# The experts' output bias: one fp32 matmul of 32 rows per tile, or one fp32r matmul of 96 rows

## The chip, the core and the metric

The kernel runs on one core of a Trainium2 chip. The metric is the device time of one execution in microseconds (us). The kernel before took 895.32, 897.18 and 899.4 us in three runs, a median of 897.18.

## What is computed

One transformer-like block over 3125 nodes of 256 features: a layer norm, a graph convolution over 53125 sorted edges, a linear-attention mixer, and then the part that matters here, a mixture of eight experts in which every node uses all eight with softmax weights:

```python
x = x + gnn(xn) + mix(xn)
# ffn on layernorm(x):
w = softmax(feat @ Wr + br)                        # nodes x 8
h = relu(bn1(einsum('bfd,edh->bfeh', x, W1) + b1))
h = relu(bn2(einsum('bfeh,ehk->bfek', h, W2) + b2))
y = einsum('bfeh,ehd->bfed', h, Wo) + bo           # bo: 8 x 256, the output bias
return einsum('bfed,fe->bfd', y, w)
```

The output bias can be taken out of the sum over experts: its share is `w @ bo`, a product that contracts over the 8 experts.

## The kernel before

Nodes are cut into 28 tiles of 112 and tiles into 7 groups of 4. A prologue (about the first 270 us) normalises, counts edges with one-hot matmuls, makes a gather table in DRAM, and runs the attention. Then come the groups, one loop body each (`group(g, prepare, ahead)`): TensorE (PE) works through the experts of group g, and between them prepares group q = g + 1: aggregation of gathered rows (`agg`, L1338, eight f16 matmuls for half a tile), the mixer's MLP (`mlp`, L1454 to L1456), projection (`project`, L1502 to L1504), transposes and routing. GpSimd (POOL) issues the gathers, eight per half tile into one of two buffers `G`; a buffer is refilled when PE has used it. The last group prepares nothing. Every engine has its own instruction stream, written out by hand, and runs it in order; semaphores tie them.

Nearly all of PE's fp32-like products are made of three fp32r products: an operand is split in a part rounded to fp32r (hi) and the remainder (lo), and hi*hi, hi*lo and lo*hi are added in PSUM. Each `three-term` layer is such a series: `layer1` L1411 to L1413 (448 columns a matmul), `layer2` L1425, L1426 and L1431, `layer3` L1443 to L1445 (256 columns).

The bias is done once per tile, four times a group:

- VectorE (DVE) makes the expert weights `wn` of the four tiles (`router_weights`, L1138), 112 x 32.
- PE transposes them into PSUM, in the bank half `MT` (`w_transpose`, L1521).
- DVE copies them to `wT`, 32 x 112 (`w_transposed`, L1142).
- PE multiplies `wT` with `bo4[:, t, :]` (`bias`, L1526) in plain fp32: 32 rows contracted, where `bo4` holds the eight bias rows of tile t and zeros for the other tiles. A PE instruction in fp32 shows in the trace as two records.
- DVE adds the product to the residual (`add_bias`, L1147, writes `xb`, which lies in `ags`); this frees the one PSUM area `MP` for the next bias.

In a group the four biases stand thus: transposed weights, layer 1 of expert 1, **bias 0**, layer 2 of expert 0, **bias 1**, an aggregation unit, **bias 2**, layer 1 of expert 2, **bias 3**, layer 2 of expert 1. On DVE `add_bias(2)` stands behind the two cuts that make lo parts for expert 1's first and expert 0's second layer (`cut_low`, L1069).

The bias rows are loaded by SyncE (SP, L288) in the prologue into a tile that POOL has zeroed (L373).

Of the kernel before, what the change touches and what calls it, by code (L numbers as in the profile page):

```python
# [20 lines left out]
N, D, E = 3125, 256, 53125  # L21
P = 112
NT = 28
NP = P * NT
TG = 4
# [3 lines left out]
EXP = 8  # L29
# [11 lines left out]
TB_SLOTS = 7  # L41
CONSTS = 16
WS = WIN // 128
# [13 lines left out]
def build(nc, x_d, edges_d, wffn_d, bn_d, wsm_d, col_d, row_d, bo_d, out_d):  # L57
    f32, f32r, f16, i32 = mybir.dt.float32, mybir.dt.float32r, mybir.dt.float16, mybir.dt.int32
    ACT = mybir.ActivationFunctionType
    ALU = mybir.AluOpType  # L60
    AX = mybir.AxisListType.X
# [9 lines left out]
    with ctx:  # L71
        def sb(name, shape, dt, where=ctx):
            return where.enter_context(nc.sbuf_tensor(name, shape, dt))
# [11 lines left out]
        ident = sb("ident", [128, 128], f32)  # L85
# [7 lines left out]
        cm = sb("cm", [128, 2], f32)  # L93
        bo4 = sb("bo4", [32, TG, D], f32)
        rd = sb("rd", [P, NT], f32)
# [14 lines left out]
        with ExitStack() as counting:  # L110
# [19 lines left out]
            vsum=[P, D], sq=[P, 512], s2=[P, 2, NH2], kvn=[P, 2, 514], xc=[P, 2, D], bsc=[P, NT], bbi=[P, NT],  # L130
            kvs=[128, 2, 128], kvt=[128, 2, 2, 128], rT=[128, 2, D], rb=[128, 2],
        )
        T = {}
# [24 lines left out]
        acc = sb("acc", [P, TG, D], f32)  # L158
# [10 lines left out]
        lg2 = sb("lg2", [P, TG, EXP], f32)  # L169
        mx = sb("mx", [P, TG], f32)  # L170
        sm = sb("sm", [P, TG], f32)
        wn = sb("wn", [P, TG, EXP], f32)
        wT = sb("wT", [TG * EXP, P], f32)
        whi = sb("whi", [128, EXP, 3, 2, D], f32r)
        with ExitStack() as raw:
# [13 lines left out]
        YP = [B[4][:P, 0:D], B[4][:P, D:2 * D], B[5][:P, 0:D], B[5][:P, D:2 * D]]  # L189
        AGG = B[6]  # L190
        MP = B[7][:P, 0:D]
# [12 lines left out]

            "wkv_ready wrest_hi wrest_lo w_hi w_lo bn_v bn_sd bn_ready rT_ps rT_sb wm_ps wm_hi wm_lo pro_over "

# [17 lines left out]
        def after(eng, name, value):  # L224

            if not isinstance(value, int) or value > 0:
                eng.wait_ge(S[name], value + 1 if name in FROM_ONE else value)
# [10 lines left out]
        def bc_in(ap, m):  # L238

            return ap.rearrange("p (n o) -> p n o", o=1).to_broadcast([ap.shape[0], ap.shape[1], m])  # L240
# [32 lines left out]
        def _(sp):  # L273
# [11 lines left out]

            sp.wait_ge(S["consts"], 1)
            for t in range(TG):
                sp.dma_start(bo4[EXP * t:EXP * t + EXP, t, :], bo_d).then_inc(S["bo_in"], 16)  # L288
            sp.dma_start(wst[:, :, :, :], wffn_d[:, 0, :, :, :]).then_inc(S["w_in0"], 16)
# [74 lines left out]
        def _(pool):  # L364
# [7 lines left out]

            pool.memset(bo4[:, :, :], 0.0).then_inc(S["consts"], 1)  # L373
            pool.memset(epsc[:, :], LN_EPS).then_inc(S["consts"], 1)
# [108 lines left out]
        def _(act):  # L483

            act.wait_ge(S["consts"], 2)
            for i in range(4):
# [10 lines left out]
            with act.Fori(0, NT) as t:  # L497
                act.activation(x_all[:, ds(t, 1), :], x_all[:, ds(t, 1), :], ACT.Identity,
                               bias=T["bbi"][:, ds(t, 1)], scale=T["bsc"][:, ds(t, 1)]).then_inc(S["base_mul"], 1)

            act.wait_ge(S["bn_v"], 1)
            act.activation(T["bntmp"][:, :, :, :], T["bntmp"][:, :, :, :], ACT.Sqrt).then_inc(S["bn_sd"], 1)
# [244 lines left out]
        def _(dve):  # L747
# [25 lines left out]
            def one_hots(c, k):  # L773
# [22 lines left out]
            row_stats(3)  # L796
            dve.wait_ge(S["consts"], 4)
            one_hots(0, 0)
# [14 lines left out]
                .then_inc(S["bsc_ready"], 1)  # L813

            dve.wait_ge(S["bn_in"], 16)
            bnv = T["bn"]
# [116 lines left out]
            def one_hot(t, half):  # L933

                if half == 0:
                    dve.wait_ge(S["win_in"], t * 16 + 16)
                    after(dve, "oh_ready", t * 2)
                    dve.tensor_scalar(dl[:, :], win[:, ds(t, 1), :, 1].rearrange("p o s -> p (o s)"),
                                      tbase[:, ds(t, 1)], None, ALU.subtract).then_inc(S["dl_ready"], 1)
                    dve.wait_ge(S["dl_ready"], t + 1)  # L940
                after(dve, "unit_done", t * 2 + (half - 1))
                dve.tensor_tensor(oh[:, half, :, :], iota_rep[:, :, :], bc_out(dl[:, half * US:half * US + US], P),
                                  ALU.is_equal).then_inc(S["oh_ready"], 1)
# [44 lines left out]
            for b in range(4):  # L988
                w = slice(32 * b, 32 * b + 32)
                ins = dve.tensor_tensor(T["kvs"][w, :, w], T["kvt"][w, 0, :, w], T["kvt"][w, 1, :, w], ALU.add)  # L990
            ins.then_inc(S["kvs_sb"], 1)
            one_hot(TG, 0)
            one_hot(TG, 1)
# [141 lines left out]
            def router_weights(q):  # L1135
                dve.wait_ge(S["r_sum"], q * 2 + 2)
                after(dve, "y_used", q * (EXP * TG))
                dve.tensor_tensor(wn[:, :, :], lg2[:, :, :], bc_in(sm[:, :], EXP), ALU.mult).then_inc(S["w_ready"], 1)  # L1138

            def w_transposed(g, last):  # L1140
                dve.wait_ge(S["mt_ps"], mt_count(g, W_AT - last) + 1)
                dve.tensor_copy(wT[:, :], MT[0:TG * EXP, 0:P]).then_inc(S["mt_lo"], 1)  # L1142

# [5 lines left out]
            def add_expert(g, e):  # L1149
                for t in range(TG):  # L1150
                    i = g * (EXP * TG) + (e * TG + t)
                    if t % 2 == 0:
                        after(dve, "y_ps", i + 2)
                    if e == 0:

                        dve.wait_ge(S["mp_free"], g * 8 + (t + 5))
                        dve.wait_ge(S["w_ready"], g + 1)
                        after(dve, "out_sent", g * 16)
                    else:
                        dve.wait_ge(S["y_used"], i - 3)  # L1160
                    dve.scalar_tensor_tensor(out=acc[:, t, :], in0=YP[t], scalar=wn[:, t, e:e + 1],  # L1161
                                             in1=xb[:, t, :] if e == 0 else acc[:, t, :],
                                             op0=ALU.mult, op1=ALU.add).then_inc(S["y_used"], 1)
# [92 lines left out]
        def _(pe):  # L1256
# [135 lines left out]
            pe.sem_inc(S["pro_over"], 1)  # L1392
            pe.wait_ge(S["bo_in"], 16 * TG)
            pe.wait_ge(S["bn_ready"], 1)
# [123 lines left out]
            def w_transpose(g, last):  # L1518
                pe.wait_ge(S["w_ready"], g + 1)
                small_bank(mt_count(g, W_AT - last), g * 8 + 4)  # L1520
                pe.transpose(MT[0:TG * EXP, 0:P], wn[:, :, :].rearrange("p t e -> p (t e)"), ident[:P, :P])\  # L1521
                    .then_inc(S["mt_ps"], 1)

            def bias(g, t, last):
                small_bank(mt_count(g, W_AT - last) + 1, g * 8 + (4 + t))
                pe.matmul(MP, wT[:, :], bo4[:, t, :], start=True, stop=True).then_inc(S["mp_ps"], 1)  # L1526

# [99 lines left out]
```

## Time and profile before

| what | us |
|---|---|
| three runs | 895.32, 897.18, 899.4 |
| span of the profiled execution | 898.4 |
| PE busy in it | 799.9 |
| DVE busy | 520.8 |
| ScalarE (ACT) busy | 448.4 |
| POOL busy | 518.6 |

The profile gives the profiled execution's span, from its first instruction to its last; it has no other time of its own beside the three runs. Matmuls are pipelined: a row's duration is longer than the distance to the next row's start, and it is the distances between starts that add up to PE's time.

### The profile page before, as it was taken

How to read it: one execution, taken by the hardware profiler on the slowest of the kernel's cores; microseconds unless marked ns; L12 is line 12 of the kernel's file. 1: busy time of each engine (PE TensorE's matmuls, PEld its weight loads, DVE VectorE, ACT ScalarE, POOL GpSimd, SP SyncE). 2: the span in 40 equal slices, each digit the busy share in tenths (PEclk: the TensorE clock that was granted, in tenths of full speed). 3: DMA queues.
4: the chain of work that ended last, by engine and by line, in shares of the span. 5: the costliest groups of instructions: out<-in, count | busy, mean ns of one | idle time of the engine just before them, and what ended most of it. 6: DMA issues, size and time to landing. Idle time of an engine off the chain costs nothing.

```text
span 898.4 us, 15106 instructions
## 1 busy us (share of the span) xinstructions
PE 799.9 (89%) x4724; PEld 724.4 (81%) x4724; DVE 520.8 (58%) x1091; ACT 448.4 (50%) x746; POOL 518.6 (58%) x527
## 2 busy tenths in 40 slices
PE   0739199996659999999999999999999999998996
PEld 0739167775648999899989998999999998987995
DVE  4896857774474556455655555455455554554453
ACT  2820734541475645555555555555555555454552
POOL 4370467667637677767767776676777777400000
PEclk9999999997869999999999999999999999999998
DMA  9640455555854333533343334433533333200000
GB/s 231 215 143 1 122 166 169 163 159 176 269 182 124 102 105 106 151 109 105 104 144 114 104 109 137 114 102 100 155 104 109 108 109 99 81 1 22 1 1 21
DMA packets 54276, 104.05 MB, mean 116 GB/s; under 512 B 13767, under 2 KB 36839, under 8 KB 54116
## 3 DMA queue, kind: packets, MB, share of 16 engines
q0 software_dynamic: 23520, 65.17, 25.8%
q1 hardware_dynamic: 25684, 26.54, 9.9%
q10 hardware_dynamic: 5040, 11.93, 3.6%
q8 instruction: 17, 0.28, 0.1%
q14 instruction: 15, 0.12, 0.0%
HBM read 84.32 MB, written 19.28 MB: 115 GB/s over the span
## 4 chain that ended last, share of the span: by engine, by line
PE 82%; DVE 6%; DMA 4%; issue 3%; POOL 2%; ACT 1%; SPq 1%; DVEq 0%; POOLq 0%; ACTq 0%; PEldq 0%
PE bank L1338 11%; PE bank L1443 6%; PE bank L1444 6%; PE bank L1445 6%; PE bank L1411 5%; PE bank L1425 5%; PE bank L1412 5%; PE bank L1413 5%; PE bank L1431 5%; PE bank L1426 5%; PE bank L1261 5%; DMA x_all<-x_in 2%; PE bank L1526 2%; POOL G L418 2%; DVE oneB L779 2%
## 5 line engine op out<-in xcount | busy, mean ns | idle before, releaser
L418 POOL DMA_INDIRECT G<-table_d,idx x448 | 466.0, 1040 | 184.1 <-issue 148.0
L617 ACT ACTIVATE t<-bank,bnbi,bnsc 128x448 f32<-128x448 f32 x224 | 156.1, 722 | 160.5 <-PE bank L1431 81.8
L1069 DVE TENSOR_TENSOR h<-t,h 128x896 fp32r<-128x896 f32 x112 | 121.8, 1092 | 192.0 <-ACT h L627 192.0
L627 ACT ACTIVATE h<-t 128x896 fp32r<-128x896 f32 x112 | 105.6, 949 | 68.0 <-PE bank L1445 67.7
L1443 PE MATMUL bank<-whi,h 128*112 128x256 f32 x448 | 130.4, 291 | 3.8 <-DVE acc L1161 3.8
L1444 PE MATMUL bank<-wlo,h 128*112 128x256 f32 x448 | 129.2, 288 | 0.0
L1445 PE MATMUL bank<-whi,h 128*112 128x256 f32 x448 | 129.0, 288 | 0.0
L1338 PE MATMUL bank<-G,oh 128*112 128x512 f16 x448 | 114.8, 400 | 4.6 <-DMA G<-table_d,idx 4.6
L1338 PEld LDWEIGHTS bank<-G,oh 128*112 128x112 f16 x448 | 100.7, 283 | 8.4 <-DMA G<-table_d,idx 4.9
L1411 PE MATMUL bank<-x2T,whi 128*128 128x448 f32 x224 | 89.9, 401 | 0.9 <-DVE x2T L1101 0.9
L1161 DVE SCALAR_TENSOR_TENSOR acc<-bank,wn,acc 112x256 f32<-112x256 f32 x196 | 81.7, 476 | 10.0 <-PE bank L1445 10.0
L1261 PE MATMUL bank<-oneB,oneA 125*49 125x64 f16 x425 | 49.6, 294 | 41.6 <-DVE oneB L779 41.6
L1443 PEld LDWEIGHTS bank<-whi,h 128*112 128x112 f32 x448 | 81.2, 181 | 4.7 <-issue 4.3
L1425 PE MATMUL bank<-h,whi 128*128 128x448 f32 x224 | 84.1, 375 | 0.0
L1261 PEld LDWEIGHTS bank<-oneB,oneA 125*49 125x49 f16 x425 | 48.9, 177 | 42.1 <-DVE oneB L779 42.1
L1412 PE MATMUL bank<-x2T,whi 128*128 128x448 f32 x224 | 82.8, 370 | 0.0
L1413 PE MATMUL bank<-x2T,wlo 128*128 128x448 f32 x224 | 82.2, 367 | 0.0
L1444 PEld LDWEIGHTS bank<-wlo,h 128*112 128x112 f32 x448 | 81.7, 182 | 0.5
L1426 PE MATMUL bank<-h,wlo 128*128 128x448 f32 x224 | 82.1, 367 | 0.0
L1445 PEld LDWEIGHTS bank<-whi,h 128*112 128x112 f32 x448 | 81.6, 182 | 0.0
L1431 PE MATMUL bank<-h,whi 128*128 128x448 f32 x224 | 54.9, 367 | 0.0
L1425 PEld LDWEIGHTS bank<-h,whi 128*128 128x128 f32 x224 | 42.0, 188 | 8.1 <-issue 4.8
(224 smaller groups left out, 1354.9 us busy)
## 6 DMA issues: line engine op xcount, KB each, us to landing
G<-table_d,idx POOLq DMA_INDIRECT x448
xnT_d<-xT ACTq DMA_DIRECT2D x28, 224.0 KB, 2.2
xg<-xnT_d SPq DMA_DIRECT2D x7, 896.0 KB, 5.3
wraw<-wffn_in ACTq DMA_DIRECT2D x7, 768.0 KB, 7.2
x_all<-x_in SPq DMA_DIRECT2D x4, 784.0 KB, 12.1
self_d<-xn SPq DMA_DIRECT2D x4, 784.0 KB, 7.1
base_d<-x_all POOLq DMA_DIRECT2D x4, 784.0 KB, 5.1
table_d<-tb POOLq DMA_DIRECT2D x14, 224.0 KB, 3.7
```

Source lines behind the costliest of these rows:

```text
L418: pool.indirect_dma_start(G[:, u, s, :], None, table_d, bass.IndirectOffsetOnAxis(ap=idx[:, k, u * US + s:u * US + s + 1], axis=0),).then_ ...
L617: act.activation(buf[:, c, :], banks[c][:, 0:GN], ACT.Relu, bias=bnbi[:, l, e, c:c + 1], scale=bnsc[:, l, e, c:c + 1]).then_inc(S[name + " ...
L1261: ins = pe.matmul(CNT[:CA, 0:CB], oneA[:, k, :, j], oneB[:, k, :, j], start=first and j == 0, stop=last and j == CH - 1, skip_group_check= ...
L1338: ins = pe.matmul(AGG[:P, :], oh[:, half, :, s], G[:, half, s, :], start=half == 0 and s == 0, stop=half == 1 and s == US - 1)
L1411: pe.matmul(H1P[c][:, 0:GN], whi[:, e, 0, k, w], x2T[:, 0, k, :], start=k == 0, stop=False)
L1412: pe.matmul(H1P[c][:, 0:GN], whi[:, e, 0, k, w], x2T[:, 1, k, :], start=False, stop=False)
L1413: ins = pe.matmul(H1P[c][:, 0:GN], wlo[:, e, 0, k, w], x2T[:, 0, k, :], start=False, stop=k == 1)
L1425: pe.matmul(H2P[c][:, 0:GN], whi[:, e, 1, k, w], h1[:, 0, k, :], start=k == 0, stop=False)
L1426: pe.matmul(H2P[c][:, 0:GN], wlo[:, e, 1, k, w], h1[:, 0, k, :], start=False, stop=False)
L1443: pe.matmul(YP[t], h2[:, 0, k, w], whi[:, e, 2, k, :], start=k == 0, stop=False)
L1444: pe.matmul(YP[t], h2[:, 0, k, w], wlo[:, e, 2, k, :], start=False, stop=False)
L1445: ins = pe.matmul(YP[t], h2[:, 1, k, w], whi[:, e, 2, k, :], start=False, stop=k == 1)
```

## The change

The bias product is made as the other products are, in fp32r from hi and lo parts, but in one matmul: the three terms are stacked along the contraction. `wn` is written three times side by side (112 x 96), so the transposed weights have 96 rows. Rows 0 to 63 of `wT` are the fp32r rounding (hi), rows 64 to 95 the remainder (lo). `bo3` has hi in rows 0 to 31, lo in rows 32 to 63 and hi in rows 64 to 95. It is made once in the prologue: twelve loads of the eight bias rows in place of four, three small DVE reductions that make a mask `bom` out of the identity matrix, four ACT copies with the mask as scale, and four DVE operations for the lo rows. POOL's zeroing of `bo4` and SP's wait for it go.

```diff
+            for i in range(3 * TG):
+                sp.dma_start(T["bo"][EXP * i:EXP * i + EXP, :], bo_d).then_inc(S["bo_in"], 16)
...
-            pool.memset(bo4[:, :, :], 0.0).then_inc(S["consts"], 1)
...
+            act.wait_ge(S["bo_in"], 16 * 3 * TG)
+            act.wait_ge(S["bo_mask"], 3)
+            for t in range(TG):
+                act.activation(bo3[:, t, :], T["bo"][:, :], ACT.Copy, scale=T["bom"][:, t:t + 1]).then_inc(S["bo_hi"], 1)
...
+            for i in range(3):
+                w = slice(TG * EXP * i, TG * EXP * (i + 1))
+                dve.reduce_sum(T["bom"][w, :], ident[w, w].rearrange("p (t e) -> p t e", e=EXP), axis=AX)\
+                    .then_inc(S["bo_mask"], 1)
...
+            dve.wait_ge(S["bo_hi"], TG)
+            low = slice(TG * EXP, 2 * TG * EXP)
+            for t in range(TG):
+                dve.scalar_tensor_tensor(out=bo3[low, t, :], in0=T["bo"][low, :], scalar=T["bom"][low, t:t + 1],
+                                         in1=bo3[low, t, :].bitcast(f32), op0=ALU.mult, op1=ALU.subtract)\
+                    .then_inc(S["bo_lo"], 1)
...
             def router_weights(q):
-                dve.tensor_tensor(wn[:, :, :], lg2[:, :, :], bc_in(sm[:, :], EXP), ALU.mult).then_inc(S["w_ready"], 1)
+                for i in range(3):
+                    dve.tensor_tensor(wn[:, i, :, :], lg2[:, :, :], bc_in(sm[:, :], EXP), ALU.mult)\
+                        .then_inc(S["w_ready"], 1)
...
             def w_transposed(g, last):
-                dve.tensor_copy(wT[:, :], MT[0:TG * EXP, 0:P]).then_inc(S["mt_lo"], 1)
+                after(dve, "mp_ps", g * 8)
+                dve.tensor_copy(wT[:, :], MT[0:3 * TG * EXP, 0:P]).then_inc(S["wt_hi"], 1)
+                dve.wait_ge(S["wt_hi"], g + 1)
+                low = slice(2 * TG * EXP, 3 * TG * EXP)
+                dve.tensor_tensor(wT[low, :], MT[low, 0:P], wT[low, :].bitcast(f32), ALU.subtract)\
+                    .then_inc(S["mt_lo"], 1)
...
             def w_transpose(g, last):
-                pe.wait_ge(S["w_ready"], g + 1)
+                pe.wait_ge(S["w_ready"], g * 3 + 3)
...
             def bias(g, t, last):
-                pe.matmul(MP, wT[:, :], bo4[:, t, :], start=True, stop=True).then_inc(S["mp_ps"], 1)
+                pe.matmul(MP, wT[:, :], bo3[:, t, :], start=True, stop=True).then_inc(S["mp_ps"], 1)
```

The place of the work in PE's stream stays. On DVE, where the loop body ends and begins, the stream reads as follows before (`acc` is the sum over experts, `aT` and `gT` are lo parts for the next group's projection, `ags` the residual with bias):

```order
L1138 TENSOR_TENSOR wn<-lg,sm 112x32 [waits y_used]
L1249 REGISTER_ALU
L1249 COMPARE_AND_BRANCH
L1095 TENSOR_TENSOR aT<-bank,aT 128x224 [waits mt_hi]
L1142 COPY wT<-bank 32x112 [waits mt_ps]
L1074 TENSOR_TENSOR gT<-t,gT 128x896 [waits g_hi]
L1147 TENSOR_TENSOR ags<-bank,x 112x256 [waits mp_ps]
```

The same place of DVE after the change (its line numbers are those of the changed kernel):

```order
L1151 TENSOR_TENSOR wn<-lg,sm 112x32 [waits y_used]
L1151 TENSOR_TENSOR wn<-lg,sm 112x32 x2
L1268 REGISTER_ALU
L1268 COMPARE_AND_BRANCH
L1107 TENSOR_TENSOR aT<-bank,aT 128x224 [waits mt_hi]
L1157 CAST wT<-bank 96x112 [waits mp_ps,mt_ps]
L1160 TENSOR_TENSOR wT<-bank,wT 32x112 [waits wt_hi]
L1086 TENSOR_TENSOR gT<-t,gT 128x896 [waits g_hi]
L1166 TENSOR_TENSOR ags<-bank,x 112x256 [waits mp_ps]
```

Two more writes of `wn` stand ahead of the branch, and `wT` is made by two instructions, the second of which waits for the first.

## Rows read from the trace of the kernel before

**Rows 1.** The page's chain of waits by engine, then windows of two groups.

```profile
PE 82%; DVE 6%; DMA 4%; issue 3%; POOL 2%; ACT 1%; SPq 1%; DVEq 0%; POOLq 0%; ACTq 0%; PEldq 0%
...
core 0: us, PE busy (x) PEld busy (x) DVE busy (x) ACT busy (x) POOL busy (x), PEclk, DMA share, GB/s
361.68:453.60 91.92, 91.92 (x559) 85.52 (x559) 50.53 (x109) 49.74 (x75) 68.51 (x69) 1.00 0.40 116
453.61:547.04 93.43, 93.43 (x558) 87.02 (x559) 50.61 (x109) 49.75 (x75) 70.29 (x69) 0.98 0.40 116
```

**Rows 2.** Timeline of PE around one group's biases: start, us, line.

```profile
368.14 0.36 PE L1413 MATMUL bank<-x2T,wlo 128*128 128x448 f32 x1
368.44 0.68 PE L1526 MATMUL bank<-bo,wT 32*112 32x256 f32 x2
369.05 0.47 PE L1425 MATMUL bank<-h,whi 128*128 128x448 f32 x1
369.35 0.36 PE L1426 MATMUL bank<-h,wlo 128*128 128x448 f32 x1
369.55 0.37 PE L1425 MATMUL bank<-h,whi 128*128 128x448 f32 x1
...
370.79 0.99 PE L1431 MATMUL bank<-h,whi 128*128 128x448 f32 x4
...
375.26 0.36 PE L1412 MATMUL bank<-x2T,whi 128*128 128x448 f32 x1
...
377.31 0.36 PE L1413 MATMUL bank<-x2T,wlo 128*128 128x448 f32 x1
...
378.51 0.36 PE L1426 MATMUL bank<-h,wlo 128*128 128x448 f32 x1
```

**Rows 3.** Timeline of PE: projection between layers 2 and 3; aggregation ahead of layer 1.

```profile
286.43 0.98 PE L1431 MATMUL bank<-h,whi 128*128 128x448 f32 x4
...
288.67 0.28 PE L1443 MATMUL bank<-whi,h 128*112 128x256 f32 x1
...
396.09 1.98 PE L1338 MATMUL bank<-G,oh 128*112 128x512 f16 x8
397.72 0.56 PE L1411 MATMUL bank<-x2T,whi 128*128 128x448 f32 x1
398.11 0.37 PE L1412 MATMUL bank<-x2T,whi 128*128 128x448 f32 x1
```

**Rows 4.** Timeline of PE in the attention stage: an fp32r matmul of 33 rows.

```profile
197.85 0.48 PE L1305 MATMUL bank<-bkvs,onesr 33*112 33x512 f32 x1
198.26 0.49 PE L1307 MATMUL bank<-wkv,xT 128*112 128x512 f32 x1
198.59 0.39 PE L1308 MATMUL bank<-wkv,xT 128*112 128x512 f32 x1
198.82 0.39 PE L1309 MATMUL bank<-wkv,xT 128*112 128x512 f32 x1
```

**Rows 5.** Timeline of DVE in the group of rows 2.

```profile
366.07 0.26 DVE L1142 COPY wT<-bank 32x112 f32<-32x112 f32 x1 [2.83 <-PE bank L1521]
...
375.63 0.42 DVE L1147 TENSOR_TENSOR ags<-bank,x 112x256 f32<-112x256 f32 x1
```

**Rows 6.** Timelines of DVE and PE in the last group.

```profile
823.63 0.19 DVE L1138 TENSOR_TENSOR wn<-lg,sm 112x32 f32<-112x32 f32 x1
823.88 0.27 PE L1521 MATMUL bank<-ident,wn 112*32 112x112 f32 x1 [1.26 <-DVE wn L1138]
...
833.82 0.42 DVE L1147 TENSOR_TENSOR ags<-bank,x 112x256 f32<-112x256 f32 x1
834.39 0.65 PE L1526 MATMUL bank<-bo,wT 32*112 32x256 f32 x2
```

**Rows 7.** Waits of POOL over four groups (361.68 to 730.87): us, times, longest.

```profile
POOL G L418 <- PE bank L1338: 13.2, 6, 3.4
```

**Rows 8.** Timelines of SP, ACT and DVE in the prologue.

```profile
15.87 1.34 SPq L288 DMA_DIRECT2D bo<-bo_in  x4
91.33 0.22 ACT L505 ACTIVATE p_cnt_ab<-bank 49x64 f32<-49x64 f32 x1 [39.97 <-PEq L1272]
216.46 0.62 DVE L942 TENSOR_TENSOR oh<-iota_rep,dl 128x896 f16<-128x896 f16 x1 [5.32 <-PE bank L1338]
```

More of the change, by code:

```diff
@@ L41 @@
 TB_SLOTS = 7
-CONSTS = 16
+CONSTS = 15
 WS = WIN // 128
@@ L93, in build @@
         cm = sb("cm", [128, 2], f32)
-        bo4 = sb("bo4", [32, TG, D], f32)
+        bo3 = sb("bo3", [3 * TG * EXP, TG, D], f32r)
         rd = sb("rd", [P, NT], f32)
@@ L130, in build @@
             vsum=[P, D], sq=[P, 512], s2=[P, 2, NH2], kvn=[P, 2, 514], xc=[P, 2, D], bsc=[P, NT], bbi=[P, NT],
-            kvs=[128, 2, 128], kvt=[128, 2, 2, 128], rT=[128, 2, D], rb=[128, 2],
+            bo=[3 * TG * EXP, D], bom=[3 * TG * EXP, TG], kvs=[128, 2, 128], kvt=[128, 2, 2, 128], rT=[128, 2, D], rb=[128, 2],
         )
@@ L171, in build @@
         sm = sb("sm", [P, TG], f32)
-        wn = sb("wn", [P, TG, EXP], f32)
-        wT = sb("wT", [TG * EXP, P], f32)
+        wn = sb("wn", [P, 3, TG, EXP], f32)
+        wT = sb("wT", [3 * TG * EXP, P], f32r)
         whi = sb("whi", [128, EXP, 3, 2, D], f32r)
@@ L203, in build @@
             "xs_hi tb_ready tb_out0 tb_out1 tb_out2 tb_out3 tb_out4 tb_out5 tb_out6 own_out win_in idx_ready "
-            "wkv_ready wrest_hi wrest_lo w_hi w_lo bn_v bn_sd bn_ready rT_ps rT_sb wm_ps wm_hi wm_lo pro_over "
+            "wkv_ready wrest_hi wrest_lo w_hi w_lo bo_mask bo_hi bo_lo bn_v bn_sd bn_ready rT_ps rT_sb wm_ps wm_hi wm_lo pro_over "
             "xc_ready tr_ps xT_hi xT_lo xT_out0 xT_out1 xT_out2 xT_out3 kv_ps sq_ready s2_ready sd_ready kn_ready v_added kv_sum kvs_sb "
@@ L211, in build @@
             "gath0 gath1 dl_ready unit_done oh_ready agg_evac alo_ready ag_ready "
-            "mt_ps mt_hi mt_lo mp_ps mp_free st_ready var_ready std_ready rs_ready nmr_ready xn2_ready "
+            "mt_ps mt_hi mt_lo wt_hi mp_ps mp_free st_ready var_ready std_ready rs_ready nmr_ready xn2_ready "
             "g_ps g_act g_hi g_lo r_ps r_lg r_max r_sub r_exp r_sum w_ready xg_in bs_in0 bs_in1 "
@@ L284, in _ @@
             sp.dma_start(wsm[:, :, :], wsm_d).then_inc(S["wsm_in"], 16)
-            sp.wait_ge(S["consts"], 1)
-            for t in range(TG):
-                sp.dma_start(bo4[EXP * t:EXP * t + EXP, t, :], bo_d).then_inc(S["bo_in"], 16)
+            for i in range(3 * TG):
+                sp.dma_start(T["bo"][EXP * i:EXP * i + EXP, :], bo_d).then_inc(S["bo_in"], 16)
             sp.dma_start(wst[:, :, :, :], wffn_d[:, 0, :, :, :]).then_inc(S["w_in0"], 16)
@@ L483, in _ @@
         def _(act):
-            act.wait_ge(S["consts"], 2)
+            act.wait_ge(S["consts"], 1)
             for i in range(4):
@@ L796, in _ @@
             row_stats(3)
-            dve.wait_ge(S["consts"], 4)
+            dve.wait_ge(S["consts"], 3)
             one_hots(0, 0)
@@ L1156, in add_expert @@
                         dve.wait_ge(S["mp_free"], g * 8 + (t + 5))
-                        dve.wait_ge(S["w_ready"], g + 1)
+                        dve.wait_ge(S["w_ready"], g * 3 + 1)
                         after(dve, "out_sent", g * 16)
@@ L1160, in add_expert @@
                         dve.wait_ge(S["y_used"], i - 3)
-                    dve.scalar_tensor_tensor(out=acc[:, t, :], in0=YP[t], scalar=wn[:, t, e:e + 1],
+                    dve.scalar_tensor_tensor(out=acc[:, t, :], in0=YP[t], scalar=wn[:, 0, t, e:e + 1],
                                              in1=xb[:, t, :] if e == 0 else acc[:, t, :],
@@ L1392, in _ @@
             pe.sem_inc(S["pro_over"], 1)
-            pe.wait_ge(S["bo_in"], 16 * TG)
+            pe.wait_ge(S["bo_lo"], TG)
             pe.wait_ge(S["bn_ready"], 1)
@@ L1518, in w_transpose @@
             def w_transpose(g, last):
-                pe.wait_ge(S["w_ready"], g + 1)
+                pe.wait_ge(S["w_ready"], g * 3 + 3)
                 small_bank(mt_count(g, W_AT - last), g * 8 + 4)
-                pe.transpose(MT[0:TG * EXP, 0:P], wn[:, :, :].rearrange("p t e -> p (t e)"), ident[:P, :P])\
+                pe.transpose(MT[0:3 * TG * EXP, 0:P], wn[:, :, :, :].rearrange("p i t e -> p (i t e)"), ident[:P, :P])\
                     .then_inc(S["mt_ps"], 1)
```

## The prediction

> **What bounds the kernel now.** I read the chain of waits first: 82% of it is PE [rows 1]. Then the windows of the groups: from 361.68 to 453.60 PE is busy for all of the 91.92 us, while DVE, ACT and POOL reach 50 to 69 [rows 1]. So in a group that prepares the next one, whatever is taken out of PE's stream is taken out of the time, until another engine is late. Last I read the starts in PE's timeline, since durations overlap.
>
> **The bias matmuls.** A 448-column fp32r matmul follows the one before it after 0.20 us (369.35 to 369.55) [rows 2]. Around bias 0 the last L1413 starts at 368.14 and the second matmul of layer 2 (L1426) at 369.35, 1.21 us later, where two steps of 0.205 would be 0.41 [rows 2]. So a bias costs 0.80 us: 0.61 from its own start to that of L1425, and about 0.1 lost on either side (0.30 in place of 0.205 ahead of L1526, and again from L1425 to L1426). Bias 3 gives the same: 377.31 to 378.51 is 1.20 [rows 2].
>
> After the change it is an fp32r matmul of 256 columns and 96 rows. The nearest row of that type and width is the projection: its twelve matmuls fill 286.43 + 4 x 0.205 = 287.25 to 288.67, 0.118 us each, with nothing lost at either side [rows 3]. None of the trace's matmuls contracts 96 rows. On one side this bounds a bias at 0.118. On the other side stands fp32r on few rows: L1305 with 33 rows and the L1307 behind it take 0.74 together (197.85 to 198.59) where two of their 512-column neighbours take 2 x 0.23, so 0.28 is lost around it [rows 4]; a bias would then cost 0.118 + 0.28 = 0.40. The outermost bound is that it costs what it does today, 0.80. I take 0.118: 96 rows need three quarters of the array's rows, as the 128-row neighbours need all, while 33 and 32 rows need a part, and the loss stands in the rows only where such a small one meets a large one.
>
> The Trainium skill (TensorEngine Tiling (Array Packing), "Key Properties") states that a change of the tiling mode drains TensorE, and its "When to Use Tiling" puts contractions of 32 and of 64 into row tiling. The trace agrees for 32 and 33 rows (about 0.1 at each side of the bias); no row shows 96. By that rule 96 rows are in no row tiling and the sum is the one below; without it the 0.40 would stand and the saving would be 7.9 us smaller.
>
> Per group, then. Bias 0 saves 1.21 - (0.205 + 0.118 + 0.205) = 0.68. Bias 1 and 2 lie around an aggregation unit: from the first L1431 (370.79) to the second matmul of layer 1 (L1412, 375.26) are 4.47 [rows 2]. New: 0.82 for four L1431, 0.118, the unit's 1.63 (396.09 to 397.72), 0.118, a loss of 0.19 that follows f16 work (397.72 to 398.11 is 0.39 in place of 0.20 [rows 3]), and 0.205: 3.08. Saved 1.39. Bias 3 saves 0.68 as well if nothing keeps it waiting.
>
> **What is late next.** Bias 3 needs `MP` free, so `add_bias(2)`, which on DVE stands behind the two cuts. Those follow the end of layer 2, which is earlier by bias 0's 0.68 alone; `add_bias(2)` ends at 375.63 + 0.42 = 376.05 [rows 5], and with 0.15 for the signal (833.82 + 0.42 to 834.39 [rows 6]) bias 3 may start at 376.20 - 0.68 = 375.52. PE would get there at 377.31 - 0.68 - 1.39 + 0.205 = 375.45. A tie: 0.07 lost. The rest of the 2.75 holds: about 2.67 us a group, six groups, 16.0 us.
>
> The weights' own path has room. `wT` is copied at 366.07 for 0.26, bias 0 comes at 368.44 [rows 2, 5]. The added subtraction, no longer than the copy, and the signal between them (0.15) make it ready at about 366.8, 1.6 us ahead of the earlier bias 0. The two more writes of `wn` (0.19 each at most [rows 6]) lie, in these groups, before PE has done the mixer's MLP, which stands ahead of the transpose. What is queued behind them on DVE is `aT` and `gT`; `gT` ends after `wT` anyway, since it waits for ACT. The transpose itself loads 96 columns of weights in place of 32; it is bounded by nothing and by its whole duration of 0.27 [rows 6], 1.9 us in seven groups. I take nothing, since PE loads weights while it multiplies.
>
> **The last group.** Here PE waits for `wn` (1.26 us, until 823.88 [rows 6]), so the two more writes count: 0.35. There is no aggregation between bias 1 and 2, so bias 3 waits for `add_bias(2)` for good: it starts 0.15 after that ends at 834.24 [rows 6], and this end moves with bias 0 less `wn`, 0.68 - 0.35 = 0.33. Bias 3 itself saves 0.91 - (0.118 + 0.205) = 0.59 behind its own start (368.44 to 369.35 [rows 2]). Together 0.9; what bias 1 and 2 save there turns into waiting.
>
> **The prologue: nothing.** SP issues eight loads more at 0.34 each (1.34 for four, from 15.87 [rows 8]), 2.7 us, and behind them stand the load of the first expert's weights and stores of normalised tiles; both are used in the loop's preparation, some 200 us later. ACT gets four copies of at most 256 columns, where it next waits 39.97 us until 91.33 [rows 8]. DVE gets three reductions of 32 x 4 (bounded by the 0.19 of `wn`) in the counting, where PE, one buffer ahead, is waited for, and four operations of 256 columns, 0.42 each by L1147 [rows 5], 1.7 us ahead of a wait of 5.32 us for PE at 216.46 [rows 8]. POOL's zeroing goes where nothing waits. If these covers failed it would be up to 2 us; if PE's counting starts sooner, 0.5 us the other way.
>
> **Sum.** 16.0 + 0.9 = 16.9 us off the profiled execution's span of 898.4, so 881.5. The median of the three runs, 897.18, is 1.2 below that span; I take 16.9 off the median: 880.3.
>
> **Rivals.** *The few-row loss stays* (0.40 a bias): 28 x 0.28 = 7.9 less saved, 888.2. For it: L1305 and L1526 both show it. Against it: it goes with 32 and 33 rows, and 112-row products in the loop stand without it. 8%.
>
> *The gathers become late.* POOL waited 13.2 us in four groups for PE to free a buffer [rows 7], 3.3 a group, and a group is to be shorter by 2.67. That leaves 0.6 a group, and where a buffer comes free late none at all. If only half of the 3.3 can be used, five groups save 1.65 each, the sixth 2.67 and the last 0.9: 885.4. Against it: the room of two buffers lies between POOL and PE. 6%.
>
> *It doesn't do what it says:* 96 rows of fp32r pass as slowly as 32 of fp32. Then 0.80 stands, `wn` costs 0.35 at the end and nothing else moves: 897.5. 3%.
>
> *Slower, by the clock.* Two groups of equal work differ by 93.43 - 91.92 = 1.5 us, and the longer one has a granted clock of 0.98 [rows 1]: a stretch at 1.2 in place of 2.4 GHz. The new waits ahead of bias 3, with shorter work around them, could bring on more such stretches. The price is 1.5 us each; from 11 more in seven groups on the change is a loss, and with three in each of six groups the time is 880.3 + 27 = 907. Against it: PE stays busy throughout, and 0.07 us is no pause. 2%.
>
> **Chances and range.** The forecast has 81% and by itself spans 876.5 to 884 (two stretches at low clock more or less, 3 us, and 1 us of prologue). The range of 8 in 10 reaches toward the first two rivals, 876 to 886. What the runs can tell from no change is 0.5%, 4.5 us. Faster by more: the forecast and the first two rivals, 95%; within: 3%; slower: 2%.
>
> **What would show it.** The bias as one record in place of two, 0.12 us ahead of the next start; 0.20 steps on both sides; groups of about 89.2 us at full clock; a wait of at most 0.1 at bias 3, and about 1 us of waiting between bias 1 and 3 of the last group. Wrong would be: steps of 0.3 around the bias, PE waiting at L1338 for gathers, or groups of 91 us and more.

## The result and the profile after

The changed kernel takes 887.22 us (median of four runs, 884.51 to 888.33), the kernel before in the same comparison 898.29 (four runs, 895.32 to 903.35). The ratio is 0.9874, interval 0.9833 to 0.9915: faster by about 11 us. The forecast was 880.3 with a range of 876 to 886, so the direction is right and the time lies 1.2 us above the range. A second comparison of the same kernel, with more runs, gives 884.95 against 897.65 (ratio 0.9869, 0.984 to 0.9897), 12.7 us. The profiled execution lasted 884.51 with a span of 882.9; the span had been forecast at 881.5.

First the parts of the execution, as windows of the trace (from, to, and length in us; busy time of each engine; granted clock of TensorE as a share of 2.4 GHz; share of the DMA engines; GB/s). The bounds are the start, the first transpose of routing weights, the last one, and the end. The kernel before:

```profile
0.00:272.28 272.28, 185.76 (x1040) 154.86 (x1040) 189.68 (x399) 118.47 (x255) 143.77 (x156) 0.94 0.55 165
272.28:823.88 551.60, 548.63 (x3306) 509.93 (x3304) 300.16 (x640) 295.64 (x446) 374.82 (x372) 0.99 0.37 106
823.88:898.40 74.52, 65.48 (x381) 59.59 (x381) 30.92 (x52) 34.30 (x45) 0.00 (x0) 0.95 0.05 13
```

The changed kernel:

```profile
0.00:272.13 272.13, 186.63 (x1040) 155.24 (x1040) 191.80 (x408) 120.05 (x259) 142.53 (x154) 0.94 0.54 165
272.13:810.52 538.39, 534.71 (x3282) 508.88 (x3280) 302.87 (x658) 295.01 (x446) 381.99 (x372) 0.99 0.37 108
810.52:882.90 72.38, 62.34 (x377) 58.19 (x377) 31.19 (x53) 34.18 (x45) 0.00 (x0) 0.96 0.05 13
```

The prologue is as long as it was (272.13 and 272.28). The six groups that prepare another one are shorter by 13.2 us, where 16.0 were forecast. The rest is shorter by 2.1, where 0.9 was.

Now the biases themselves. Timeline of PE in the changed kernel, the places of [rows 2] (start, duration, line; the bias is L1545, layer 1 L1430 to L1432, layer 2 L1444 to L1450, aggregation L1357):

```profile
365.18 0.37 PE L1432 MATMUL bank<-x2T,wlo 128*128 128x448 f32 x1
365.38 0.28 PE L1545 MATMUL bank<-bo,wT 96*112 96x256 f32 x1
365.50 0.37 PE L1444 MATMUL bank<-h,whi 128*128 128x448 f32 x1
365.71 0.37 PE L1445 MATMUL bank<-h,wlo 128*128 128x448 f32 x1
...
367.94 0.28 PE L1545 MATMUL bank<-bo,wT 96*112 96x256 f32 x1
368.06 1.97 PE L1357 MATMUL bank<-G,oh 128*112 128x512 f16 x8
369.69 0.47 PE L1545 MATMUL bank<-bo,wT 96*112 96x256 f32 x1
369.99 0.37 PE L1430 MATMUL bank<-x2T,whi 128*128 128x448 f32 x1
...
372.24 0.36 PE L1432 MATMUL bank<-x2T,wlo 128*128 128x448 f32 x1
372.44 0.36 PE L1545 MATMUL bank<-bo,wT 96*112 96x256 f32 x1
372.64 0.37 PE L1444 MATMUL bank<-h,whi 128*128 128x448 f32 x1
```

One record where there were two; 0.20 ahead of it, 0.12 from its start to the next start, 0.21 after that. The 0.10 on either side is gone. From L1432 to L1445 around bias 0 it is 0.53 where [rows 2] had 1.21. At bias 3 the step is 0.20 in place of 0.12: the tie with `add_bias(2)` was forecast to cost 0.07. The loss after f16 work now stands behind bias 2 (0.30).

Two groups of the changed kernel, as windows like those of [rows 1]:

```profile
360.21:449.40 89.19, 89.19 (x555) 85.09 (x555) 51.07 (x112) 49.64 (x76) 69.73 (x69) 1.00 0.41 119
449.40:540.88 91.48, 91.12 (x555) 86.74 (x555) 51.09 (x112) 49.65 (x76) 69.50 (x69) 0.98 0.40 117
```

At full clock a group is 89.19 long, against 91.92 before [rows 1]: 2.73 less, where 2.67 was forecast. So the price of the bias was right to a few hundredths. The second group holds a stretch at the low clock, and with it begins the list of where the 2.8 us of the six groups went: in the changed kernel's trace four of the six groups hold such a stretch (from 354.6, 535.5, 716.4 and 805.1, 3.4 us each), in that of before three (358.0, 542.3, 818.8), which is 1.5 us by the windows of [rows 1]. The second group also holds a wait that the kernel before did not have. Waits of PE in the changed kernel from 358.73 to 725 (what waited for what: us, times, longest):

```profile
PE bank L1357 <- DMA G<-table_d,idx: 0.7, 2, 0.4
```

And the page's chain of waits of the changed kernel:

```profile
PE 47%; POOL 25%; issue 13%; DVE 6%; DMA 4%; ACT 2%; SPq 0%; POOLq 0%; DVEq 0%; ACTq 0%; PEldq 0%
```

And what POOL waited for in the same stretch, which answers [rows 7]:

```profile
POOL G L416 <- PE bank L1357: 1.7, 2, 0.8
```

POOL's 13.2 us of waiting for a free buffer have become 1.7, and the chain, 82% PE before [rows 1], now has 25% on POOL and 13% on "issue". Read alone, that says that the gathers bound the changed kernel. The wait that connects them, though, is 0.7 us. A chain tells who came last, not by how much; the experiments had to decide what POOL is worth.

In the last group, DVE's weights and PE's waits (answering [rows 6]):

```profile
810.07 0.39 DVE L1151 TENSOR_TENSOR wn<-lg,sm 112x32 f32<-112x32 f32 x3
810.86 0.27 DVE L1157 CAST wT<-bank 96x112 fp32r<-96x112 f32 x1 [0.40 <-PE bank L1540]
811.16 0.27 DVE L1160 TENSOR_TENSOR wT<-bank,wT 32x112 fp32r<-32x112 f32 x1
...
810.52 0.30 PE L1540 MATMUL bank<-ident,wn 112*96 112x112 f32 x1 [1.47 <-DVE wn L1151]
...
816.59 0.34 PE L1545 MATMUL bank<-bo,wT 96*112 96x256 f32 x1 [0.61 <-DVE ags L1166]
820.35 0.34 PE L1545 MATMUL bank<-bo,wT 96*112 96x256 f32 x1 [0.96 <-DVE ags L1166]
```

The three writes of `wn` take 0.39 together, so the two more cost 0.20 and not 0.35, and PE's wait for them grew from 1.26 to 1.47. With 1.5 for the stretch and 0.7 for the gathers this makes 2.4 of the 2.8. Biases 2 and 3 wait 0.61 and 0.96 for `add_bias`, 1.57 together, where the prediction had about 1.

### The profile page after: what moved, and what is told of

Its sections match the earlier page's. It is cut to its first block, busy times and chain, and to the rows that moved or that the text cites. A ratio compares the mean times of both kernels' runs of the same rounds, so it can differ in the third digit from the quotient of the medians.

```text
span 882.9 us, 15107 instructions
## 1 busy us (share of the span) xinstructions
PE 783.7 (89%) x4696; PEld 722.3 (82%) x4696; DVE 525.9 (60%) x1119; ACT 449.2 (51%) x750; POOL 524.5 (59%) x526
## 4 chain that ended last, share of the span: by engine, by line
PE 47%; POOL 25%; issue 13%; DVE 6%; DMA 4%; ACT 2%; SPq 0%; POOLq 0%; DVEq 0%; ACTq 0%; PEldq 0%
POOL G L416 24%; PE bank L1357 6%; PE bank L1280 5%; PE bank L1462 4%; PE bank L1463 3%; PE bank L1464 3%; PE bank L1430 3%; PE bank L1431 3%; PE bank L1432 3%; PE bank L1444 3%; PE bank L1445 2%; PE bank L1450 2%; DMA x_all<-x_in 2%; DVE oneB L781 2%; PE bank L1326 1%
## 5 line engine op out<-in xcount | busy, mean ns | idle before, releaser
L416 POOL DMA_INDIRECT G<-table_d,idx x448 | 472.9, 1056 | 167.5 <-issue 144.4
L1462 PE MATMUL bank<-whi,h 128*112 128x256 f32 x448 | 130.5, 291 | 3.8 <-DVE acc L1180 3.8
L1464 PE MATMUL bank<-whi,h 128*112 128x256 f32 x448 | 129.2, 288 | 0.0
L1357 PE MATMUL bank<-G,oh 128*112 128x512 f16 x448 | 114.2, 399 | 5.4 <-DMA G<-table_d,idx 5.4
L1357 PEld LDWEIGHTS bank<-G,oh 128*112 128x112 f16 x448 | 100.7, 284 | 7.8 <-DMA G<-table_d,idx 5.0
L1430 PE MATMUL bank<-x2T,whi 128*128 128x448 f32 x224 | 89.3, 399 | 0.9 <-DVE x2T L1113 0.9
L1462 PEld LDWEIGHTS bank<-whi,h 128*112 128x112 f32 x448 | 81.6, 182 | 4.6 <-issue 4.3
L1444 PE MATMUL bank<-h,whi 128*128 128x448 f32 x224 | 82.8, 370 | 0.0
L1432 PE MATMUL bank<-x2T,wlo 128*128 128x448 f32 x224 | 82.3, 367 | 0.0
L1445 PE MATMUL bank<-h,wlo 128*128 128x448 f32 x224 | 82.2, 367 | 0.0
L1464 PEld LDWEIGHTS bank<-whi,h 128*112 128x112 f32 x448 | 81.8, 183 | 0.0
L1450 PE MATMUL bank<-h,whi 128*128 128x448 f32 x224 | 54.8, 367 | 0.0
L1430 PEld LDWEIGHTS bank<-x2T,whi 128*128 128x128 f32 x224 | 42.7, 191 | 4.8 <-DVE x2T L1113 1.2
```

What stands on the lines that cost most here:

```text
L416: pool.indirect_dma_start(G[:, u, s, :], None, table_d, bass.IndirectOffsetOnAxis(ap=idx[:, k, u * US + s:u * US + s + 1], axis=0),).then_ ...
L1357: ins = pe.matmul(AGG[:P, :], oh[:, half, :, s], G[:, half, s, :], start=half == 0 and s == 0, stop=half == 1 and s == US - 1)
L1430: pe.matmul(H1P[c][:, 0:GN], whi[:, e, 0, k, w], x2T[:, 0, k, :], start=k == 0, stop=False)
L1432: ins = pe.matmul(H1P[c][:, 0:GN], wlo[:, e, 0, k, w], x2T[:, 0, k, :], start=False, stop=k == 1)
L1444: pe.matmul(H2P[c][:, 0:GN], whi[:, e, 1, k, w], h1[:, 0, k, :], start=k == 0, stop=False)
L1462: pe.matmul(YP[t], h2[:, 0, k, w], whi[:, e, 2, k, :], start=k == 0, stop=False)
```

## The experiments

Four theories were held against each other. **T**: the bias costs 0.118 us because 96 rows of fp32r drain nothing; few rows would. **G**: the shorter groups are bound by POOL's gathers. **C**: at equal clock the gain is as forecast, but the changed kernel spends more time at TensorE's low clock. **D**: the bias was simply worth some 12.5 us.

Time at the low clock is worked out for each execution from its span and its mean granted clock: 2 x (1 - clock) x span, since the low level is half the high one. Where PE sets the time, a microsecond of it costs half a microsecond. For a whole execution that is an upper estimate: by the windows above, 0.94 over 272 us is some 33 us at the low clock ahead of the groups, where PE often waits for others, against some 11 in the six groups (0.99 over 538).

### The same kernel again, and fewer gathers

`after_again` is the changed kernel unaltered. `after_7g` and `before_7g` issue seven of a half tile's eight gathers; the eighth buffer holds zeros:

```diff
-                for s in range(US):
+                for s in range(US - 1):
...
-                pe.wait_ge(S[f"gath{half}"], (t + 1) * (US * 16))
+                pe.wait_ge(S[f"gath{half}"], (t + 1) * ((US - 1) * 16))
```

`after_noidx` leaves POOL's copies of the indices out; the gathers read the loaded window itself, and POOL's loop is written out:

```diff
-                        bass.IndirectOffsetOnAxis(ap=idx[:, k, u * US + s:u * US + s + 1], axis=0),
+                        bass.IndirectOffsetOnAxis(ap=win[:, k, u * US + s, 0:1], axis=0),
```

> The changed kernel once more, for more runs and a second trace. Its first profiled execution had a span of 882.9, 15.5 below that of before, close to the 16.9 forecast, but the median of its runs was 11.1 below. Theory G (gathers): POOL, which waited 13.2 us for PE in four groups before, waits 1.7 now, so POOL and PE need about the same time per group, and in most executions the gathers are late; expected: median 885 to 888, and in the trace PE waits for gathers, 2 us or more in sum. Rival N (noise): the few runs of either kernel happened to lie apart; expected: the ratio moves to about 0.983 (15 us), and PE waits for gathers below 1 us. Rival P (price): a bias costs more than the 0.12 us that the first trace shows in some executions; expected: biases of 0.2 to 0.4 us in the trace.

> The changed kernel with seven gathers per half tile in place of eight; the eighth slot holds zeros, so an eighth of the edges is left out, and PE's work stays the same. POOL needs some 10 us less a group and about 10 us less ahead of the loop. Theory G: without a POOL limit the loop runs at PE's pace, groups of 89.2 us plus 1.5 per stretch at low clock, no waits for gathers, and the distance to before_7g is 16 to 17 us. Rival N: the same distance as between the full kernels when measured often, about 15. Rival P: 11.

> The kernel before with seven gathers per half tile in place of eight (an eighth of the edges is left out; the eighth slot holds zeros). Groups of 91.9 us as with eight, since PE did not wait for gathers in them; shorter only ahead of the loop, about 10 us: 887 or so. It is the control for after_7g. Theory G: 16 to 17 us above after_7g. Rival N: about 15 above. Rival P: 11 above.

> The changed kernel with POOL's copies of the indices taken out (28 copies of 0.2 to 0.65 us): the gathers read their indices from the window tile itself, with the loop over tiles written out on POOL. All of the computation is kept. Theory G: POOL gets 1 to 2 us of room a group, the gathers are in time again, and the kernel gains 2 to 6 us over the changed one: 881 to 884. Rival N and rival P: no change against the changed kernel.

Measured, with the kernel before at 897.65 (17 runs): `after_again` 884.95 (0.9869, 0.984 to 0.9897), `after_7g` 880.75 (0.9823, 0.9793 to 0.9853), `before_7g` 898.5 (1.0011, 0.9989 to 1.0033), `after_noidx` 882.23 (0.9846, 0.9807 to 0.9884). Fewer gathers do nothing for the kernel before and 4 us for the changed one. That looks like theory G, but only 0.8 us of waiting for gathers is there to be removed in the trace of `after_again` (0.45 and 0.38). Two other things moved in `after_7g`: its first transpose of weights starts at 268.46 (274.16 in `after_again`), and its mean time at the low clock is 53.3 us (56.5). Windows from the first transpose of weights to the last, in `after_again`, `after_7g` and `after_noidx`:

```profile
274.16:809.56 535.40, 531.53 (x3281) 505.42 (x3279) 302.79 (x658) 294.92 (x446) 382.27 (x372) 0.99 0.37 109
268.46:802.76 534.30, 531.27 (x3281) 505.54 (x3280) 302.82 (x658) 295.15 (x446) 328.25 (x328) 0.99 0.33 98
270.19:804.61 534.42, 531.40 (x3282) 505.60 (x3280) 303.00 (x658) 294.92 (x446) 371.69 (x351) 0.99 0.37 109
```

Each of the three holds two stretches at the low clock, and in the last two PE waits for no gather. So the gathers are worth about 1 us in the groups; what else `after_7g` gained in its trace lies ahead of them. There the expectation for `before_7g` missed: it had 887, and an eighth fewer gathers moved its first transpose of weights only from 272.28 to 272.01.

### More work for POOL

The opposite edit, in both kernels: three copies per tile whose result nobody uses, ahead of POOL's index copy.

```diff
+                for j in range(3):
+                    pool.tensor_copy(junk[:, j:j + 1, :], win[:, ds(t, 1), :, 0])
```

> The changed kernel with three useless copies on POOL ahead of each of the 28 index copies (same size, into a scratch tile): about 0.6 us more for POOL per tile, 2.4 us a group, and nothing more for any other engine. Theory G (POOL has become as long as PE): most of it shows, 5 groups with gathers x 1.5 to 2.4, 7 to 12 us slower than the changed kernel, and PE waits for gathers in the trace. Rival N (the runs of the changed kernel were noise, POOL has room): within 2 us of the changed kernel.

> The kernel before with the same useless copies on POOL, the control. Theory G: POOL waited 3.3 us a group for PE, so 2.4 more still fit: 0 to 2 us slower than before. Rival N: also 0 to 2. If instead it is 8 us or more slower, POOL was already the bound and theory G is wrong in saying that the change made it so.

`after_slow` takes 884.77 (0.9863, 0.984 to 0.9886), `before_slow` 897.0 (1.0003, 0.9982 to 1.0023); before was 897.22. Windows of three groups of `after_slow`:

```profile
362.19:451.30 89.11, 89.11 (x556) 84.96 (x555) 51.16 (x112) 49.64 (x76) 69.68 (x81) 1.00 0.41 119
451.30:542.69 91.39, 90.80 (x555) 86.45 (x555) 51.17 (x112) 49.57 (x76) 69.50 (x81) 0.98 0.40 117
542.69:631.82 89.13, 89.13 (x555) 85.00 (x555) 51.03 (x112) 49.72 (x76) 67.96 (x79) 1.00 0.40 117
```

POOL executes 81 instructions where the changed kernel's group had 69, and the group is no longer. Theory G wanted 7 us or more, so as an explanation of the missing microseconds it has fallen. The waits for gathers are 0.59 and 0.46 here, still about 1 us in an execution. The copies did not make POOL busier, though (69.68 in the first group, 69.73 in the changed kernel's): its gathers took 68.0 us of the group in place of 69.9, so the copies found room in the gathers' own time.

### What the bias costs, by rows and by type

`hi32` multiplies only the 32 hi rows in fp32r (the two other terms of the bias product are left out). `fp32_96` keeps the 96 rows and makes both operands fp32.

```diff
-                pe.matmul(MP, wT[:, :], bo3[:, t, :], start=True, stop=True).then_inc(S["mp_ps"], 1)
+                pe.matmul(MP, wT[0:32, :], bo3[0:32, t, :], start=True, stop=True).then_inc(S["mp_ps"], 1)
```

```diff
-        bo3 = sb("bo3", [3 * TG * EXP, TG, D], f32r)
+        bo3 = sb("bo3", [3 * TG * EXP, TG, D], f32)
...
-        wT = sb("wT", [3 * TG * EXP, P], f32r)
+        wT = sb("wT", [3 * TG * EXP, P], f32)
```

> The changed kernel with the bias matmul on the first 32 rows alone, in fp32r (the two terms with lo parts are left out); all else as in the changed kernel. It tells few rows from plain fp32. Theory T (the 0.1 us lost on either side of a bias belongs to the change between a matmul on few rows and one on many): a bias costs 0.12 + 0.2 = 0.32 us or, after the 33-row matmul of the attention stage, 0.40; the steps around it are 0.3. Rival F (the loss belongs to plain fp32): 0.12, as with 96 rows. In time: T 0 to 6 us above the changed kernel, by how much of it the gathers hide; F none.

> The changed kernel with the operands of the bias kept in plain fp32 (dtype of bo3 and wT), 96 rows, where the lo rows come out zero. Theory T: two passes without a loss at the sides, 0.45 to 0.61 us a bias in place of 0.80. Rival F: 0.80 as before. In time: T 5 to 10 us below the kernel before; F none below.

`hi32` takes 890.64 (0.9933, 0.9911 to 0.9955), `fp32_96` 888.57 (0.9906, 0.9878 to 0.9935). Timeline of PE in `hi32`, bias 3 between layers 1 and 2:

```profile
370.61 0.37 PE L1431 MATMUL bank<-x2T,whi 128*128 128x448 f32 x1
370.81 0.37 PE L1432 MATMUL bank<-x2T,wlo 128*128 128x448 f32 x1
371.11 0.37 PE L1545 MATMUL bank<-bo,wT 32*112 32x256 f32 x1
371.41 0.47 PE L1444 MATMUL bank<-h,whi 128*128 128x448 f32 x1
371.73 0.36 PE L1445 MATMUL bank<-h,wlo 128*128 128x448 f32 x1
```

And in `fp32_96`, bias 0 at the same kind of place:

```profile
365.27 0.36 PE L1432 MATMUL bank<-x2T,wlo 128*128 128x448 f32 x1
365.47 0.59 PE L1545 MATMUL bank<-bo,wT 96*112 96x256 f32 x2
365.72 0.56 PE L1444 MATMUL bank<-h,whi 128*128 128x448 f32 x1
366.12 0.37 PE L1445 MATMUL bank<-h,wlo 128*128 128x448 f32 x1
```

With 32 rows the steps are 0.30, 0.30 and 0.32: 0.10 is lost ahead of the bias, 0.30 passes from its start to the next (0.12 with 96 rows), and 0.11 is lost behind. From L1432 to L1445 it is 0.92; two steps of 0.205 leave 0.51 for the bias. With 96 rows in fp32 the step ahead is 0.20, nothing lost, and L1432 to L1445 is 0.85, which leaves 0.44; half of that shows behind L1444's start. The four corners, for one bias: fp32 on 32 rows 0.80 [rows 2], fp32 on 96 rows 0.44, fp32r on 32 rows 0.51, fp32r on 96 rows 0.12. The distance repeats in the six groups of each trace (0.89 to 0.92 and 0.84 to 0.85). Theory T had 0.32 or 0.40 for `hi32`, which is too little, and 0.45 to 0.61 for `fp32_96`; by the steps it holds, and the larger half of the change's gain is not the type: 0.36 comes from the rows alone with fp32 kept. The Trainium skill (TensorEngine Tiling (Array Packing), "Key Properties" and "When to Use Tiling") has a drain at a change of the tiling mode, with contractions of 32 in row tiling; the runs agree, with 0.39 us lost at a matmul of 32 rows between full ones in fp32r and nothing at one of 96; the traces show the loss, not a mode.

### The clock

Where do the stretches come from? Timeline of PE in the changed kernel, the end of a routing block (L1532 to L1534: 24 matmuls of 8 columns, from 532.33) and the layer 3 (L1462 to L1464) behind it:

```profile
534.52 0.24 PE L1534 MATMUL bank<-wrs,x2T 128*112 128x8 f32 x1
534.61 0.35 PE L1462 MATMUL bank<-whi,h 128*112 128x256 f32 x1
534.80 0.28 PE L1463 MATMUL bank<-wlo,h 128*112 128x256 f32 x1
...
535.27 0.28 PE L1464 MATMUL bank<-whi,h 128*112 128x256 f32 x1
535.39 0.33 PE L1462 MATMUL bank<-whi,h 128*112 128x256 f32 x1
535.52 0.42 PE L1463 MATMUL bank<-wlo,h 128*112 128x256 f32 x1
535.74 0.42 PE L1464 MATMUL bank<-whi,h 128*112 128x256 f32 x1
```

The step goes from 0.12 to 0.21: the clock has fallen to the low level, with PE busy without a gap, right behind 2.3 us in which matmuls of 8 columns took 0.10 each. A fall right behind the block is what every group with a stretch shows in the ten traces that keep the 24 together: in 26 of their 60 groups the clock falls 0.2 to 1.6 us behind the block's last matmul, in the other 34 it does not fall. (The Trainium skill, TensorE: Matmul & The Clock Gate, "HAM oscillation — how this bites in real kernels", lays such falls to gaps in which PE is idle; this trace shows one without a gap, and decides.) So the routing was taken apart in both kernels: a tile's six matmuls stand ahead of the next tile's transpose, some microseconds apart, and the last six where all 24 stood. No matmul is added or removed.

```diff
+                    if t:
+                        route_tile(q, t - 1)
                 transposes(xn2[:, t, :], mt_of(q, t))
...
                     layer1(q, 0)
-                    route(q)
+                    small_bank(mt_count(q, X_AT[3]) + 1, q * 8 + 4)
+                    route_tile(q, TG - 1)
                 layer3(g, EXP - 1)
```

> The kernel before with the routing of a group taken apart: the six 8-column matmuls of a tile stand ahead of the next tile's transpose, the last six where all 24 stood; the same matmuls in all. Theory C (the missing 3 to 4 us went into low-clock stretches, and these fall where 24 matmuls of 8 columns stand in a row): the 3.4 us stretches in the group loop, three in the trace of before, go; at some 1.7 us each 897.4 becomes 892 to 895. Theory D (the bias was worth 12.5 us and no more, and the stretches have another cause): they stay, 897 within 1.5.

> The changed kernel with the same edit. Theory C: its five stretches in the loop go, about 885 becomes 875 to 879, and the difference to the kernel before with the edit is 15 to 17 us, as the sum of the bias steps has it. Theory D: 884 to 886, or, if the stretches go and the bias is worth 12.5 us, as far below the kernel before with the edit as without it, 11.5 to 13.5 us.

> The changed kernel with the routing taken apart and without POOL's index copies (gathers read the loaded window itself, POOL's loop is written out): as a version that may beat both. Theory C: 1 us or less below the changed kernel with the routing alone taken apart, since PE waits for no gather, 874 to 879. A theory by which POOL's gathers hold the loop: 3 us or more below it.

Measured, with before at 897.2 (17 runs): `before_spread` 897.29 (1.0007, 0.9987 to 1.0027), `after_spread` 881.17 (0.9814, 0.9792 to 0.9837), `spread_noidx` 882.39 (0.9813, 0.9785 to 0.9842). Windows of four groups of `before_spread`, then of `spread_noidx`:

```profile
360.61:452.55 91.94, 91.93 (x560) 85.61 (x559) 50.59 (x109) 49.76 (x76) 69.95 (x69) 1.00 0.40 118
...
636.47:728.43 91.96, 91.95 (x560) 85.62 (x559) 50.61 (x109) 48.80 (x75) 69.96 (x69) 1.00 0.41 118
```

```profile
359.92:449.17 89.25, 89.24 (x555) 85.16 (x555) 51.17 (x112) 49.71 (x76) 69.41 (x65) 1.00 0.42 121
...
627.62:716.98 89.36, 89.35 (x556) 85.22 (x555) 51.12 (x112) 48.73 (x75) 69.52 (x65) 1.00 0.42 121
```

In both traces no stretch is left in these groups, and the two between the rows shown are within 0.04 us of the first of each. So the block of small matmuls does set them off. It is not so in the sixth group: in all three traces a stretch stays there (from 804.2, 793.7 and 790.8), behind two sets of six with 0.98 us of idle PE between them. `after_spread` has one stretch in its first five groups, and another cause for it. The window of that group:

```profile
446.90:540.33 93.43, 91.42 (x555) 86.14 (x555) 51.04 (x112) 49.62 (x76) 71.16 (x69) 0.98 0.40 116
```

In the timeline of PE within it:

```profile
510.16 3.68 PE L1357 MATMUL bank<-G,oh 128*112 128x512 f16 x8 [1.67 <-DMA G<-table_d,idx]
```

PE waited 1.67 us for a gather, the clock fell at 510.4, and the group took 4.2 us more. Here, in one group, the gathers did what theory G said. In `spread_noidx`, with the index copies gone as well, PE waits for no gather in the loop; its median is no lower for it.

Taken apart in both kernels, the difference is 897.29 - 881.17 = 16.1 us, where it was 12.7 in `after_again`'s comparison; theory C had 15 to 17, theory D 11.5 to 13.5. That is weak support for C. By the intervals of the ratios 12.7 may be 9.2 to 14.4, and 16.1 has some 2.7 us either way (an estimate from both intervals), so the two are not clear of each other. And each time that C gave missed: `before_spread` was to fall to 892 to 895 and did not, `after_spread` (875 to 879) and `spread_noidx` (874 to 879) lie above. Nor do the stretches in the groups carry the difference: the edit takes the kernel before from three to one in the traces, with no gain in the median, and the changed kernel from two (`after_again`) to two. The last group shows a cost of the edit: PE reaches the last transpose of weights sooner, and waits 2.30 us for DVE's `wn` where it waited 1.26 [rows 6], with a stretch at the low clock ahead of it and one after (from 804.2 and 821.3) in place of one.

The mean time at the low clock over all runs of a comparison, and the mean span less half of it (us):

| kernel | at the low clock | span less half of it |
|---|---|---|
| before, three comparisons | 49 to 51 | 870 to 871 |
| changed (4 runs), again (6), with more POOL work | 54.9, 56.5, 56.9 | 857.8, 854.8, 854.8 |
| before, routing taken apart | 48.1 | 871.8 |
| changed, routing taken apart | 45.4 | 857.2 |

The changed kernel has 5 to 6 us more at the low clock in an execution. That these are stretches in the groups is not shown: its own trace holds four there, `after_again`, `after_7g`, `after_noidx` and `after_slow` two each, and `before`, `before_7g` and `before_slow` three, three and one. Nor that they cost a half: among the 141 executions whose clock is listed, taken kernel by kernel, a microsecond more at the low clock goes with 0.22 us more span (standard error 0.03). By that, 5 to 6 us are 1 to 1.5 us, an estimate, and the last column takes off too much. Theory D fails in the windows: at an equal number of stretches the six groups alone are 14.7 us shorter (547.1 and 532.4, worked out below).

`after_spread` has the lowest median of the kernels that leave nothing out: 881.17, 3.8 us below the changed kernel's 884.95, each in its own comparison with before; the intervals of the two ratios, up to 0.9837 and from 0.984, only just lie apart.

## Why the prediction was right, and where it failed

- **PE bounds the groups: right.** At full clock a group gave back 2.73 us of the 2.75 that PE was relieved of; the two groups of `after_again` in which PE waited for a gather gave back 2.1.
- **0.118 us a bias: right.** 0.12 by the trace. `hi32` shows that the few-row loss is real and that it was right to give it to 32 and 33 rows and not to 96. The upper bound taken from L1305 [rows 4], 0.40, was somewhat low for 32 rows: 0.51.
- **The tie at bias 3: right.** 0.08 lost; 0.07 was forecast.
- **The last group: too little.** It was put at 0.9, of which `wn` took 0.35 and the biases gave 1.27. `wn` took 0.20. The window behind the last transpose, where the biases lie, is 2.1 shorter, at a granted clock of 0.96 in place of 0.95; half of that difference at the low clock is about 0.7 to 0.9, so the biases' part is some 1.2 to 1.4, as forecast.
- **The prologue at nothing: right.** The twelve loads take 4.04 us of SP's queue where four took 1.34 [rows 8], and the loop begins no later for it. In the four traces without the new prologue PE begins the first transpose of weights at 271.28 to 272.28, in the nine looked at with it at 268.46 to 274.21, mean about 271.8 in both. The spread is the larger one there.
- **The step that failed is the last of the sum: "I take 16.9 off the median".** It carries a saving read from one profiled execution whole to the median, with everything else in the execution as it was. Measured were 11.1, 12.7 and 12.5 us (`after_slow`), so 4.2 and 4.4 are missing in the later two. On the traces the sum nearly held: the changed kernel's spans of 882.9, 882.0 (`after_again`) and 881.5 (`after_slow`) are 15.5 to 16.9 below 898.4, the last two with a stretch less in the groups. But that span belongs to a long execution. The prediction sets the median 1.2 below it, a time against a span; a time is some 1.6 us more than the span of its own execution (884.51 and 882.9), so like for like the median was 2.8 below. And the changed kernel's traces are of short ones: in its own comparison and those of `after_again`, `after_7g`, `after_noidx` and `after_slow` the profiled execution was 1.3 to 3.8 us faster than the median.
- **Two terms that the sum put at nothing.** The first is the wait for gathers. The six groups, less 1.5 us for each stretch, take 547.1 us before and 532.4 in `after_again`, 14.7 less; in `after_7g` it is 531.3, 15.8 less, which is the forecast 16.0 less the 0.20 of `wn`. So the groups' sum was right but for 1.1 us of gathers. The second is the clock: 5 to 6 us more at the low clock, by the runs worth 1 to 1.5. Together that is 2 to 2.5 of the 4.2 to 4.4.
- **The rival on gathers** had their room right (3.3 us a group, all but used up) and the result wrong: used-up room is not yet a wait. Its time, 885.4, lies nearer to the runs than the forecast by luck, since its mechanism cost 1 us and not 5. (In the rival on the clock, a loss begins with 12 more stretches of 1.5 us, not 11.)
- **Chance.** The four runs of the first comparison lie 2.3 us above the repeat's median, which would have been in the range. That part is scatter between executions, and the range, made from one execution, had left little for it.

Open: where the other 2 us or so of the median went, since no trace shows one of the changed kernel's slower executions; where its additional time at the low clock lies; and why the same routing block sets off a stretch in some groups and not in others. Open too is why `before_spread`, with one stretch in its groups where `before` had three, is no faster in the median.

## What to carry to other kernels

A small matmul between large ones is priced by what it does to its neighbours: here 32 rows in place of 96 cost 0.36 to 0.39 us each, more than fp32 in place of fp32r (0.29 to 0.32). A saving that is read from one trace is checked against the span of that trace; before it is taken off a median, ask how far that execution lies from the median (here 2.8 us) and what each engine that had room will do when the room is gone (here 1 us). Stretches at the low clock can come from a block of narrow matmuls on a busy PE; spreading the block removed those behind it from five of six groups, but the median of the kernel before did not move. A chain of waits that swings from one engine to another shows a tie; add useless work to the new engine before calling it the bound.

## What was not expected of the hardware

The clock fell with PE busy without a gap, behind 2.3 us of 8-column matmuls, and each such stretch in a group cost 1.5 us; over whole executions, though, a microsecond at the low clock went with only 0.22 us of span. In fp32r, 32 rows of 256 columns took 0.30 us from start to start, where 96 rows took 0.12. Twelve more POOL instructions a group in the changed kernel changed neither its groups (89.11) nor its time, although POOL stood on 25% of the chain that ended last.
